# Attention front: 192-row contractions of Q, K and V split as 128 + 64 rows, the 64-row parts of two products on two halves of the array

**Trace summary.** The page is one execution under the profiler, slowest core; times in us unless marked ns, Lnnn a source line. Parts: engine busy times, 40 slices in busy tenths (PEclk is TensorE's granted clock), DMA queues, the critical chain, the costliest instruction groups (busy, mean ns, idle before and its releaser), DMA issues. The chain is left out here.

```text
span 1529.6 us, 19626 instructions
## 1 busy us (share of the span) xinstructions
PE 1250.7 (82%) x5818; PEld 830.2 (54%) x5819; DVE 1045.2 (68%) x1960; ACT 708.3 (46%) x1486; POOL 755.1 (49%) x492
## 2 busy tenths in 40 slices
PE   6895636287999989899978899888898159999996
PEld 4342313143555555545535688777777137777775
DVE  3699776899999898999998457657666413333232
ACT  1147522576868677686753355434342022222221
POOL 2038863578778585877774201433335712222222
PEclk9796767699999999999999899979787569999998
DMA  5100000440404123030500011212101112222221
GB/s 162 53 1 0 28 9 27 150 133 19 133 1 133 47 85 119 13 132 0 161 1 0 8 54 41 68 48 65 51 20 28 39 47 37 36 35 38 35 37 21
DMA packets 71129, 80.89 MB, mean 53 GB/s; under 512 B 13230, under 2 KB 62917, under 8 KB 70969
## 3 DMA queue, kind: packets, MB, share of 16 engines
q1 hardware_dynamic: 51778, 68.50, 14.4%
q0 software_dynamic: 17152, 9.24, 4.4%
q10 hardware_dynamic: 2136, 2.37, 0.5%
HBM read 48.74 MB, written 30.01 MB: 51 GB/s over the span
## 5 line engine op out<-in xcount | busy, mean ns | idle before, releaser
L1346 POOL TENSOR_TENSOR Bx<-dtz,Bb 128x984 f32<-128x984 f32 x128 | 289.3, 2282 | 37.3 <-DVE hs L1229 37.3
L1229 DVE TENSOR_TENSOR_SCAN hs<-ps,Bx 128x492 f32<-128x492 f32 x256 | 287.7, 1165 | 23.3 <-POOL Bx L1346 13.6
L1100 ACT ACTIVATE ps<-dt,A 128x324 f32<-128x324 f32 (+1 forms) x512 | 212.1, 454 | 78.0 <-DVE hs L1229 77.9
L956 PE MATMUL ps<-hs,b_id 128*128 128x492 f32 x512 | 238.3, 588 | 12.1 <-DVE y L1195 9.6
L2059 POOL DMA_INDIRECT out<-yt,dest x48 | 74.0, 1543 | 222.0 <-DVE yt L2046 216.7
L1239 DVE TENSOR_TENSOR hs<-hs,ps 128x984 f32<-128x984 f32 x128 | 150.1, 1173 | 1.9
L1940 PE MATMUL e_ps<-W,xT 97*128 (+1 forms) x384 | 139.9, 507 | 1.8 <-ACT xT L1994 1.0
L956 PEld LDWEIGHTS ps<-hs,b_id 128*128 128x128 f32 x512 | 92.1, 193 | 85.9 <-issue 80.0
L2032 DVE COPY hT__9520<-e_ps 128x768 f32<-128x768 f32 x48 | 46.0, 958 | 132.1 <-PE e_ps L1949 131.8
L1844 POOL TENSOR_TENSOR c_x<-c_x,bro 82x192 f32<-82x192 f32 x32 | 19.6, 614 | 186.2 <-DVE c_x L1690 185.8
L1959 PE MATMUL e_ps<-W,hT__9520 128*128 x576 | 109.2, 327 | 0.8 <-DVE yb L2040 0.8
(11 more groups left out here) (251 smaller groups left out, 2444.2 us busy)
## 6 DMA issues: line engine op xcount, KB each, us to landing
Bb<-b_rows SPq DMA_DIRECT2D x32, 656.0 KB, 7.0
buckets<-b_zero SPq DMA_DIRECT2D x8, 2288.0 KB, 15.4
xg<-buckets SPq DMA_DIRECT2D x48, 104.0 KB, 1.9
xc<-in_xcol SPq DMA_DIRECT2D x4, 1176.0 KB, 9.3
W<-in_w1d SPq DMA_DIRECT2D x8, 582.0 KB
W<-in_w2d SPq DMA_DIRECT2D x8, 576.0 KB
out<-H SPq DMA_DIRECT2D x8, 246.0 KB
H<-P SPq DMA_DIRECT2D x4, 294.0 KB
```

The source lines that it names most:

```text
L956: mm = pe.matmul(ps[:, BANK_Y + h, 0:HALF], ident[:], f2(hs[:, s % LONG])[:, h * HALF:(h + 1) * HALF], start=s == 0, stop=s == STATE - 1)
L1100: a = act.activation(ps[:, BANK_A + h, c:c + w].rearrange("p (g t) -> p g t", t=S)[:, :, 1:S], dt[:, (par + t // STATE) % 2, m, g0 * S:g1 ...
L1229: v.tensor_tensor_scan(f2(hs[:, t % LONG])[:, c], ps[:, BANK_A + h, 0:HALF], f2(Bx[:, t % RING])[:, c], 0.0, ALU.mult, ALU.add).then_inc(s ...
L1346: g.tensor_tensor(Bx[:, t % RING], dtz[:, p], Bb[:, p, t % STATE, :].rearrange("p (a n) -> p a n", a=1).broadcast_to([128, NI, N]), ALU.mu ...
```

**Timings so far.**

| | us |
|---|---|
| median of three runs | 1529.9 (1527.57 to 1532.54) |
| profiled execution | 1531.46 |
| its span | 1529.6 |
| TensorE busy in the span | 1250.7 (82%) |
| VectorE busy | 1045.2 (68%) |
| ScalarE busy | 708.3 (46%) |
| GpSimd busy | 755.1 (49%) |
| mean granted clock of TensorE | 0.895 of full speed |

**Task.**

```python
x2 = _ln(x, ln1_g, ln1_b)                       # B x 82 x 192
qkv = x2 @ in_proj_w.T + in_proj_b              # contraction over 192
q, k, v = jnp.split(qkv, 3, axis=-1)            # 12 heads of 16
scores = jnp.einsum('bqhd,bkhd->bhqk', q, k) / jnp.sqrt(jnp.float32(Dh))
attn = jax.nn.softmax(scores, axis=-1)
ao = jnp.einsum('bhqk,bkhd->bqhd', attn, v).reshape(B, S, D)
x = x + (ao @ out_proj_w.T + out_proj_b)
xm = _ln(x, ln2_g, ln2_b).reshape(B * S, D)
logits = xm @ router_w.T + router_b             # top 2 of 8 experts, then the experts
```

**Modification.** The split of the 192 rows goes from 96 + 96 to 128 + 64. Two products are computed together: first the 128-row matmul of each, then the 64-row matmul of the first on rows 0 to 63 of the array and that of the second on rows 64 to 127, each into its own bank. For that the last 64 rows of x2T stand twice, written by two ScalarE instructions, so keep_rows has three in place of two. The transposes of x2 are 128 columns wide and overlap (columns 0 to 127 and 64 to 191). A pair waits for both of its banks before its first matmul. The host arrangement of the weights follows.

```diff
--- before.py
+++ after.py
@@ -77,7 +77,9 @@
 V_QB = 114
 V_KB = 117
 V_ROW = 120
-V_N = 121
+V_X2_G = 121
+V_X2_B = 123
+V_N = 125
 
 
 CH = 4
@@ -571,10 +573,10 @@
 
     fr = Stage()
     mv = sb("c_mv", [S, B, 2]); root = sb("c_root", [S, 2, B]); st = sb("c_stats", [S, B, 6]); nh = sb("c_nh", [S, 2, B])
-    wqk = sb("wqk", [HD, 2, 6, 128]); wv = sb("wv", [HD, 2, D]); wao = sb("wao", [HD, 2, D]); wr = sb("wr", [HD, 2, EXPERTS])
+    wqk = sb("wqk", [128, 9, 128]); wv = sb("wv", [128, 2, D]); wao = sb("wao", [HD, 2, D]); wr = sb("wr", [HD, 2, EXPERTS])
     bro = sb("bro", [S, 2 * D + EXPERTS]); cs = sb("c_cst", [S, cst.shape[1]]); qb = sb("qb", [128, 3])
     kB = sb("kB", [128, 2, 3, G, 4, S]); V = sb("V", [S, 2, G, HEADS, DH + 1]); XS = sb("XS", [S, 2, G, RW]); inc = sb("c_inc", [S, EXPERTS, G + 1])
-    turned = sb("c_turned", [HD, G * D]); x2 = turned[0:S].rearrange("p (g c) -> p g c", g=G); x2T = sb("x2T", [HD, 2, N])
+    turned = sb("c_turned", [HD, G * D]); x2 = turned[0:S].rearrange("p (g c) -> p g c", g=G); x2T = sb("x2T", [128, 2, N])
     qT = sb("qT", [128, 2, 3, N])
     r1, r12 = root[:, 0, :], root[:, 1, :]
     s_w = sem("c_w"); s_cst = sem("c_cst"); s_qb = sem("c_qb"); s_x2 = sem("c_x2s"); s_tr = sem("c_tr"); s_x2T = sem("c_x2T")
@@ -622,31 +624,41 @@
         pe.wait_ge(s_x2, 1)
         for k in range(2):
             for q in range(G):
-                mm = pe.transpose(ps[0:HD, BANKS[f"RT{k}"], q * S:(q + 1) * S], x2[:, q, k * HD:(k + 1) * HD], ident[0:S, 0:S])
+                mm = pe.transpose(ps[:, BANKS[f"RT{k}"], q * S:(q + 1) * S], x2[:, q, k * 64:k * 64 + 128], ident[0:S, 0:S])
             mm.then_inc(s_tr, 1)
 
-    def project(pe, name, m_, done):
+    def project(pe, names, n, place, done):
         for k in range(2):
-            mm = pe.matmul(ps[:, BANKS[name], 0:N], wqk[:, k, m_, :], x2T[:, k, :], start=k == 0, stop=k == 1)
-        mm.then_inc(done, 1)
-
-    def values(pe):
-        for h in range(2):
-            for c in range(2):
-                for k in range(2):
-                    mm = pe.matmul(ps[0:S, BANKS[f"V{h}"], c * D:(c + 1) * D], x2T[:, k, (2 * h + c) * S:(2 * h + c + 1) * S],
-                                   wv[:, k, :], start=k == 0, stop=k == 1)
-            mm.then_inc(s_v, 1)
+            pe.matmul(ps[:, place(names[k]), 0:N], wqk[:, 2 * n + k, :], x2T[:, 0, :], start=True, stop=False)
+        for k in range(2):
+            c = slice(64 * k, 64 * k + 64)
+            pe.matmul(ps[:, place(names[k]), 0:N], wqk[c, 6 + n, :], x2T[c, 1, :], start=False, stop=True).then_inc(done[k], 1)
+
+    def values(pe, place):
+        for c in range(2):
+            for h in range(2):
+                q = 2 * h + c
+                pe.matmul(ps[0:S, place(f"V{h}"), c * D:(c + 1) * D], x2T[:, 0, q * S:(q + 1) * S], wv[:, 0, :], start=True, stop=False)
+            for h in range(2):
+                q, r = 2 * h + c, slice(64 * h, 64 * h + 64)
+                mm = pe.matmul(ps[0:S, place(f"V{h}"), c * D:(c + 1) * D], x2T[r, 1, q * S:(q + 1) * S], wv[r, 1, :], start=False, stop=True)
+                if c == 1:
+                    mm.then_inc(s_v, 1)
 
     def scale_bias(act):
         act.activation(qb[:], vec[:, V_QB:V_QB + 3], ACT.Copy, scale=0.25).then_inc(s_qb, 1)
         act.wait_ge(s_qb, 1)
 
     def keep_rows(act, j, place):
-        for k in range(2):
-            act.wait_ge(s_tr, j * 2 + (k + 1))
-            act.activation(x2T[:, k, :], ps[0:HD, place(f"RT{k}"), 0:N], ACT.Identity, bias=vec[0:HD, V_LN1_B + k:V_LN1_B + k + 1],
-                           scale=vec[0:HD, V_LN1_G + k:V_LN1_G + k + 1]).then_inc(s_x2T, 1)
+        high = slice(64, 128)
+        act.wait_ge(s_tr, j * 2 + 1)
+        act.activation(x2T[:, 0, :], ps[:, place("RT0"), 0:N], ACT.Identity, bias=vec[:, V_X2_B:V_X2_B + 1],
+                       scale=vec[:, V_X2_G:V_X2_G + 1]).then_inc(s_x2T, 1)
+        act.wait_ge(s_tr, j * 2 + 2)
+        for rows in (high, slice(0, 64)):
+            a = act.activation(x2T[rows, 1, :], ps[high, place("RT1"), 0:N], ACT.Identity, bias=vec[high, V_X2_B + 1:V_X2_B + 2],
+                               scale=vec[high, V_X2_G + 1:V_X2_G + 2])
+        a.then_inc(s_x2T, 1)
 
     def keep_queries(act, j, par, place):
         for m_ in range(3):
@@ -983,20 +995,17 @@
                 post(last, 1, 11, None)
                 pe.wait_ge(fr.s_w, 16 * 6)
                 pe.wait_ge(fr.s_x2T, 2)
-                fr.project(pe, "Q0", 0, fr.s_q)
-                fr.project(pe, "Q1", 1, fr.s_q)
-                fr.project(pe, "Q2", 2, fr.s_q)
-                fr.project(pe, "K0", 3, fr.s_k)
+                fr.project(pe, ("Q0", "Q1"), 0, fr.place, (fr.s_q, fr.s_q))
+                fr.project(pe, ("Q2", "K0"), 1, fr.place, (fr.s_q, fr.s_k))
                 post(last, 1, 12, None)
                 post(last, 1, 13, None)
                 pe.wait_ge(fr.s_qT, 2)
-                fr.project(pe, "K1", 4, fr.s_k)
-                fr.project(pe, "K2", 5, fr.s_k)
+                fr.project(pe, ("K1", "K2"), 2, fr.place, (fr.s_k, fr.s_k))
                 post(last, 1, 14, None)
                 post(last, 1, 15, None)
                 pe.wait_ge(fr.s_qT, 3)
                 pe.wait_ge(fr.s_kT, 1)
-                fr.values(pe)
+                fr.values(pe, fr.place)
 
             tok.tensor(pe, tail)
             program(pe, first, step, pre, post, ending, side_first=True, done=EARLY, late=late)
@@ -1494,40 +1503,33 @@
                         pe.wait_ge(s_free, r * per + at)
                         return
 
-            def turn(src, names, done, i):
+            def turn(src, names, done, i, rows=HD, step=HD):
                 for k in range(2):
                     free(names[k], i)
                     for q in range(G):
-                        mm = pe.transpose(ps[0:HD, bank(names[k]), q * S:(q + 1) * S], src[:, q, k * HD:(k + 1) * HD],
+                        mm = pe.transpose(ps[0:rows, bank(names[k]), q * S:(q + 1) * S], src[:, q, k * step:k * step + rows],
                                           ident[0:S, 0:S])
                     mm.then_inc(done, 1)
 
-            def project(name, m_, done, j):
-                free(name, j - 1)
-                for k in range(2):
-                    mm = pe.matmul(ps[:, bank(name), 0:N], wqk[:, k, m_, :], x2T[:, k, :], start=k == 0, stop=k == 1)
-                mm.then_inc(done, 1)
+            def project(names, n, done, j):
+                free(names[0], j - 1)
+                free(names[1], j - 1)
+                fr.project(pe, names, n, bank, done)
 
             def front(j, par, q):
                 if q == 0:
                     pe.wait_ge(s_x2, j + 1)
-                    turn(x2, ("RT0", "RT1"), s_tr, j - 1)
+                    turn(x2, ("RT0", "RT1"), s_tr, j - 1, 128, 64)
                 if q == 1:
                     pe.wait_ge(s_x2T, j * 2 + 2)
-                    for m_ in range(3):
-                        project(f"Q{m_}", m_, s_q, j)
-                    project("K0", 3, s_k, j)
+                    project(("Q0", "Q1"), 0, (s_q, s_q), j)
+                    project(("Q2", "K0"), 1, (s_q, s_k), j)
                 if q == 2:
-                    project("K1", 4, s_k, j)
-                    project("K2", 5, s_k, j)
+                    project(("K1", "K2"), 2, (s_k, s_k), j)
                 if q == 3:
-                    for h in range(2):
-                        free(f"V{h}", j - 1)
-                        for c in range(2):
-                            for k in range(2):
-                                mm = pe.matmul(ps[0:S, bank(f"V{h}"), c * D:(c + 1) * D], x2T[:, k, (2 * h + c) * S:(2 * h + c + 1) * S],
-                                               wv[:, k, :], start=k == 0, stop=k == 1)
-                        mm.then_inc(s_v, 1)
+                    free("V0", j - 1)
+                    free("V1", j - 1)
+                    fr.values(pe, bank)
 
             def route(i, par, q):
                 if q == 0 and is_round(i - 2):
@@ -2071,6 +2073,13 @@
     return out
 
 
+def _two_thirds(a):
+
+    import numpy as np
+    a = np.asarray(a).reshape(192)
+    return np.stack([a[0:128], np.concatenate([a[128:192], a[128:192]])], axis=1)
+
+
 def _mixed(loc, g):
 
     import numpy as np
@@ -2120,6 +2129,7 @@
                                      "tok_f1_pwb", "tok_f2_pwb", "tok_alpha", "attn_w_norm1", "attn_w_ffn_norm",
                                      "ffn_ln1_g", "ffn_ln1_b", "ffn_ln2_g", "ffn_ln2_b")]
     cols += [thirds(t["attn_b_dt"]), thirds(t["attn_D_skip"]), thirds(_heads(bq)), thirds(_heads(bk)), np.arange(128, dtype=f32)[:, None]]
+    cols += [_two_thirds(t["ffn_ln1_g"]), _two_thirds(t["ffn_ln1_b"])]
     a["vecs"] = np.concatenate(cols, axis=1)
     a["pwb_row"], a["lng_row"], a["lnb_row"] = t["tok_f3_pwb"], t["tok_ln_g"], t["tok_ln_b"]
     a["cls_row"] = np.broadcast_to(t["tok_cls"].reshape(1, 192), (32, 192))
@@ -2136,8 +2146,10 @@
```

(8 more changed lines are left out.)

**Predicted.** Routing rounds were taken as bound by the loop from logits through VectorE to the prefix matmul. Logits 1.0 us later five times gave +5 us, the other three fronts about 0: 1534 us, range 1525 to 1541.

**Outcome.** New time over old: 1.0132, so slower.

The changed kernel takes 1556.2 us in the median of four runs (1545.5 to 1557.5), against 1531.2 us (1527.6 to 1539.8) for the kernel before: a ratio of 1.0132, 95% interval 1.0081 to 1.0182. The two medians are 25 us apart, and the ratio stands for about 20 us. The forecast was 1534 us.

A forecast was written before the change was run, and what follows sets the result against it.

The forecast's parts named there:

- VectorE's chain from the router logits to the prefix sums sets the routing rounds: Five routing rounds: the loop from logits through VectorE to the prefix matmul sets the order; only what moves logits counts fully.
- the logits come 1.0 us later, five times, +5 us: Routing rounds: later Q/K pairs and the third keep_rows pass, 0.5 us each, delay logits 1.0 us, five times: +5 us.
- The wait of the token turns: Second token turn waits for the third keep_rows pass (0.6 us); TensorE already waits 0.26 us there, so 0.5 us more.
- The two pairs of Q0 to K0: Q2 and K0 wait until Q0 and Q1 are drained; second pair ends near 5.1 us, 0.5 us later than before.
- a wait costs its own length and the clock nothing: Whole sum: added waits entered at their own lengths, 0.5 us each in a routing round, with no term for TensorE's clock.
- the three rounds that route nothing stay as long as they are: Three fronts without the routing loop: +0.5 - 0.3 - 0.35 us each, about 0; -1 us each with full overlap.
- two 64-row matmuls overlap by half: Q/K pairs: only one fp32 matmul's second pass overlaps the other's first; a pair takes about 2.0 us, against 2.29.
- the forecast 0.35 us: Values, 8 matmuls in 2.76 us: 0.35 us saved per front, at most 0.69 us.
- savings behind the logits are lost: Routing rounds: savings in K1/K2 and the values, behind the logits, only lengthen TensorE's wait for VectorE.

**Why the prediction was wrong.**

**The main cause.** The change makes the path of each routing round longer by waits for ScalarE, and TensorE's clock falls to half behind them. The cheapest-looking part, the third ScalarE pass that writes the last 64 rows of x2T twice, sets off the larger part of it. That pass alone, on the kernel before, gave 1555.6 us against 1534.9 (ratio 1.0132, the same as the whole change). Taking it from the changed kernel gave 1544.6 us, 11.6 us less than with it. The pair order and its bank waits alone gave 1542.4 us. The parts do not add up: alone they cost 20.7 and 7.5 us, together 21 to 25.

**That VectorE's chain from the router logits to the prefix sums sets the routing rounds, so that only what moves the logits counts: right at full clock, and not below it.** VectorE's wait for the logits grew from 23.5 to 33.0 us. With TensorE's clock held by repeated matmuls, the chain takes 19.8 us in the kernel before and 19.9 us in the changed one, and the round of the changed kernel is 2.44 us longer, 2.35 us of it ahead of the logits. But in the first routing round of the changed kernel as it stands, with a clock of 0.71, VectorE waits for TensorE four times inside the chain, and the chain takes 23.9 us in place of 19.7.

**That the logits come 1.0 us later, five times, +5 us: too small by more than half, and the first of the failed steps.** At full clock they come 2.35 us later. The wait of the token turns was put at 0.5 us and measured 0.77. The wait of 0.26 us from which it was sized stands in a stretch at half clock (0.50 in 1010 to 1020 us); at full clock that wait is 0.96 us. The two pairs of Q0 to K0 were put at 0.5 us more than before; they take 5.25 us against 4.41, so 0.84. Their end was forecast well (5.1 us); the time before was taken as 4.58 us, the end of the last matmul, though the logits start at 4.41. The third term, 0.71 us, was missed: the logits use the same PSUM bank as Q2. Before, Q2 was drained while K0 was computed; now Q2 and K0 end together, and the logits wait for Q2's drain. Five rounds make 12 us.

**That a wait costs its own length and the clock nothing: the second failed step, and the larger one for the outcome.** The sum had no term for the clock, although it stood at 0.79 to 0.91 in the routing rounds before. The run with the third pass alone shows what a wait leads to: a second wait of 0.59 us beside one of 0.96 us, and behind it more than 10 us at 1.2 GHz, in which 24 small matmuls take 3.45 and not 1.87 us. Its four routing rounds took 183.8 us against 169.0, 14.8 us more, where the longer path itself (2.13 us in place of 1.50 from the first pass on x2T to the scores) makes 2.5 us in four rounds. The kernel before with repeated matmuls in place of its waits is 24 us faster (1509.0 against 1533.0 us): that much the falls already cost before. The Trainium skill says in "TensorE: Matmul & The Clock Gate", section "What's actually happening", that the default state of the array is the throttled one and activity releases it. The trace agrees that the release can come late: behind the second wait the clock stayed at 1.2 GHz for 13.6 us while TensorE had no gap at all.

**That the three rounds that route nothing stay as long as they are: the third failed step.** They were put at about 0 together and took 96.3 us against 92.8. With TensorE's clock nearly held they took 96.5 us against 92.8. In two of them the second pair of products waits 1.1 to 1.2 us for Q's drains.

**How the loss divides.** With the clock nearly held in both kernels by repeated matmuls the change still costs 20.5 us (1529.5 against 1509.0). Their profiled executions, 19.2 us apart, show where: 11.8 us in five rounds whose logits come later, 3.7 us in the three rounds ahead of them, 1.7 and 4.3 us behind the logits of the first and fifth routing round, where the clock of the changed kernel was not held (0.96 in 960 to 1000 us, 0.91 in 1120 to 1160 us), less 2.5 us ahead of the attention. In the kernels without repeated matmuls the four rounds differ by 19.1 us. The longer path at full clock explains 4 x 2.44 = 9.8 us of that; that the rest is the clock's is worked out and not isolated. It falls on the first two of these rounds, 11.0 and 5.5 us longer than before, and hardly on the others, 1.8 and 0.8 us. The profile of the changed kernel has besides 3.3 us ahead of the attention, in code that the change did not touch.

**That two 64-row matmuls overlap by half, so that a pair takes 2.0 us: the time is right by luck, the mechanism wrong.** A pair of K1 and K2 takes 1.99 us at full clock (892.13 to 894.12 us in the changed kernel), before 2.25. But the 64-row passes of the two products start together, two at 893.37 and two at 893.75 us, so they overlap wholly; that alone would make about 1.7 us. The step into the 64-row passes, the step between them and the step out of them take 0.37 to 0.38 us each in place of 0.28, and that eats more than half of the gain. Without a partner a 128 + 64 product took 1.50 us against 1.10. For the values almost nothing is left of the forecast 0.35 us: 2.53 us against 2.60.

**That savings behind the logits are lost: right.** K1, K2 and the values save about 0.3 us a round, and TensorE waits for VectorE at the prefix sums in both kernels (up to 4.5 us in this one, 4.8 before). The Trainium skill warns in "TensorEngine Tiling (Array Packing)", section "PSUM Bottleneck", that tiling speeds up TensorE and not the draining of PSUM. Here the draining even became later: both products of a pair end together, and TensorE waits 1.14 us for two drains of 0.5 us each.

**What to carry to other kernels.**

A wait of TensorE is not priced by its length: look at what the granted clock does behind it, and test it with one run in which TensorE repeats work in place of waiting; here that run was 24 us faster than the kernel it came from. Before a wait is read from a row, look at the clock of that stretch: the same wait was 0.26 us at half clock and 0.96 us at full clock. When two products are made to end together, list every tile that shares their banks, since each of them then waits for a drain that used to be hidden. And an extra pass on an engine that is busy only 46% of the span is on the path if the next stage waits for its last instruction.

**What the runs showed of the hardware.**

- One more short wait can cost many times its length. Behind 0.96 us and 0.59 us, with four transposes between, TensorE's granted clock was 0.54 over the next 10 us, all of them busy; behind the single wait of 0.96 us at the same place of a round it was 1.00 in the kernel before (1062 to 1072 us). This is no simple rule of length: behind equal waits of 4.8 us the clock of the kernel before fell in turn for about 7 and about 17 us (0.91 and 0.79 over 40 us).
- Matmuls whose results are not needed pay in place of waits: the values' matmuls took 6.7 us in place of 2.8 us in each routing round, and the round became 4 us shorter (38.3 against 42.2 us on average), by a granted clock of 1.00 in place of 0.85.
- The 64-row passes of two fp32 matmuls on two halves of the array start at the same time (two records at 893.37 and two at 893.75 us).
- Going from 128 to 64 rows and back is not free: the steps next to a 64-row pass take 0.37 to 0.38 us in place of 0.28 (328 fp32 columns), so a product of 128 + 64 rows alone takes 1.50 us, one of 96 + 96 rows 1.10 us, and a pair on two halves 1.99 us.
